# Relative attention with the four heads as the innermost index

## The diff under test

The tiles P, Lq, Lk, Bq, Bk, Bd, the tables and the bands in DRAM get the head as innermost index. A row of four heads is then one piece in every transfer. The products with Bk, P and Bd as stationary operand, `maximum`, `end_sums` and the write of P step over four elements (16 bytes). P is stored once for a group, by two transfers in place of four, and the order of SyncE's work in a step changes. The product that adds the second key tile to the first query tile's scores writes queries 64 to 111 (48 columns of weights) in place of all 112.

```diff
-        P = [r.sb(f"P{w}", [TP, NA, 4, T]) for w in range(2)]
-        Lk = [[r.sb(f"Lk{w}{t}", [TP, 4, LEN_K[t]]) for t in range(NA)] for w in range(2)]
-        Bk = [r.sb(f"Bk{w}", [TP, NA, 4, T]) for w in range(4)]
+        P = [r.sb(f"P{w}", [TP, NA, T, 4]) for w in range(2)]
+        Lk = [[r.sb(f"Lk{w}{t}", [TP, LEN_K[t], 4]) for t in range(NA)] for w in range(2)]
+        Bk = [r.sb(f"Bk{w}", [TP, NA, T, 4]) for w in range(4)]
...
-                    diag = bands[w][1][t].rearrange("h (p w) -> p h w", w=BAND_ROW[1][t] + 1)
-                    sp.dma_start(diag[:, :, c0:c0 + LEN_K[t]], Lk[w][t][:, :, :]).then_inc(kband_stored[w].sem, 16)
+                    diag = bands[w][1][t].rearrange("(p w) -> p w", p=TP)
+                    sp.dma_start(diag[:, 4 * c0:4 * (c0 + LEN_K[t])], Lk[w][t][:, :, :].rearrange("p m h -> p (m h)")).then_inc(kband_stored[w].sem, 16)
...
-                    rows = bands[w][1][t][:, 0:TP * row].rearrange("h (p w) -> p h w", w=row)
-                    sp.dma_start(Bk[b][:, t, :, lo:hi], rows[:, :, 64:64 + hi - lo]).then_inc(kbias_loaded[b].sem, 16)
+                    rows = bands[w][1][t][0:TP * row * 4].rearrange("(p w) -> p w", p=TP)
+                    sp.dma_start(Bk[b][:, t, lo:hi, :].rearrange("p j h -> p (j h)"), rows[:, 4 * 64:4 * (64 + hi - lo)]).then_inc(kbias_loaded[b].sem, 16)
...
-            def store_p(it, G, p):
+            def store_p(it, G):
                 w = G % 2
-                sp.wait_ge(exp_done.sem, exp_done.at(it, 2 * G + p))
+                sp.wait_ge(exp_done.sem, exp_done.at(it, 2 * G + 1))
...
             def step(it, g, p, have):
-                if have(g):
-                    store_p(it, g, p)
                 if p == 0:
+                    if have(g + 2):
+                        store_q_band(it, g + 2)
                     if have(g - 1):
                         load_pband(it, g - 1)
                     if have(g + 2):
-                        store_q_band(it, g + 2)
                         load_k_bias(it, g + 2)
                 else:
+                    if have(g):
+                        store_p(it, g)
                     if have(g + 3):
                         store_k_band(it, g + 3)
...
-                        h, c1 = 2 * p + i, (32, TP)[a]
-                        nc.tensor.matmul(S[i][:, a, 0:TP], Bk[b][:, 0, h, a * TP:(a + 1) * TP], ident[:TP, :TP],
+                        h, c1, r0 = 2 * p + i, (32, TP)[a], (64, 0)[a]
+                        nc.tensor.matmul(S[i][:, a, 0:TP], Bk[b][:, 0, a * TP:(a + 1) * TP, h], ident[:TP, :TP],
                                          start=False, stop=False, skip_group_check=True)
-                        ins = nc.tensor.matmul(S[i][:, a, TP:TP + c1], Bk[b][:, 1, h, a * TP:(a + 1) * TP], ident[:TP, 0:c1],
+                        ins = nc.tensor.matmul(S[i][r0:TP, a, TP:TP + c1], Bk[b][:, 1, r0 + a * TP:(a + 1) * TP, h], ident[:TP, 0:c1],
                                                start=False, stop=True, skip_group_check=True)
...
-                            ins = nc.tensor.transpose(PTp[i][:, t, a * TP:(a + 1) * TP], P[G % 2][:, a, 2 * p + i, t * TP:(t + 1) * TP],
+                            ins = nc.tensor.transpose(PTp[i][:, t, a * TP:(a + 1) * TP], P[G % 2][:, a, t * TP:(t + 1) * TP, 2 * p + i],
...
-                        ins = nc.tensor.transpose(Bt[:NBUCK, i, a * TP:(a + 1) * TP], Bd[G % 2][:, a, 2 * p + i, 0:NBUCK], ident[:TP, :TP])
+                        ins = nc.tensor.transpose(Bt[:NBUCK, i, a * TP:(a + 1) * TP], Bd[G % 2][:, a, 0:NBUCK, 2 * p + i], ident[:TP, :TP])
...
-                nc.scalar.activation(P[w][:, a, h, :], Z[u][:, :], ACT.Exp, scale=-1.0, bias=nmax[:, u:u + 1],
+                nc.scalar.activation(P[w][:, a, :, h], Z[u][:, :], ACT.Exp, scale=-1.0, bias=nmax[:, u:u + 1],
...
-                        out=Z[u][:, :], in0=S[i][:, a, 0:T], in1=Bq[b][:, a, 2 * p + i, :], scale=1.0, scalar=-NEG,
+                        out=Z[u][:, :], in0=S[i][:, a, 0:T], in1=Bq[b][:, a, :, 2 * p + i], scale=1.0, scalar=-NEG,
...
-                        out=junk[u][:, 0:LEFT[a]], in0=P[G % 2][:, a, h, 0:LEFT[a]], in1=left[:, a, 0:LEFT[a]], scale=1.0,
+                        out=junk[u][:, 0:LEFT[a]], in0=P[G % 2][:, a, 0:LEFT[a], h], in1=left[:, a, 0:LEFT[a]], scale=1.0,
```

More of the change, by code:

```diff
@@ L625, in relative_attention @@
         left = r.sb("left", [TP, NA, T])
-        zero = r.sb("zero", [TP, 4, 337])
+        zero = r.sb("zero", [TP, 4 * 337])
         none = r.sb("none", [TP, 1])
         raw = [[r.sb(f"raw{s}{g}", [128, 4, 64]) for g in range(HG)] for s in range(2)]
-        tabq = [[r.sb(f"tabq{a}{g}", [128, 4, R62]) for g in range(HG)] for a in range(NA)]
-        tabk = [r.sb(f"tabk{g}", [128, 4, R62]) for g in range(HG)]
+        tabq = [[r.sb(f"tabq{a}{g}", [128, R62, 4]) for g in range(HG)] for a in range(NA)]
+        tabk = [r.sb(f"tabk{g}", [128, R62, 4]) for g in range(HG)]
         end_q = [r.sb(f"end_q{g}", [128, 1]) for g in range(HG)]
@@ L638, in relative_attention @@
         vs = [r.sb(f"v{w}", [TP, NA, 128]) for w in range(4)]
-        P = [r.sb(f"P{w}", [TP, NA, 4, T]) for w in range(2)]
-        Lq = [[r.sb(f"Lq{w}{a}", [TP, 4, LEN_Q[a]]) for a in range(NA)] for w in range(2)]
-        Lk = [[r.sb(f"Lk{w}{t}", [TP, 4, LEN_K[t]]) for t in range(NA)] for w in range(2)]
-        Bq = [r.sb(f"Bq{w}", [TP, NA, 4, T]) for w in range(4)]
-        Bk = [r.sb(f"Bk{w}", [TP, NA, 4, T]) for w in range(4)]
-        Bd = [r.sb(f"Bd{w}", [TP, NA, 4, 64]) for w in range(2)]
+        P = [r.sb(f"P{w}", [TP, NA, T, 4]) for w in range(2)]
+        Lq = [[r.sb(f"Lq{w}{a}", [TP, LEN_Q[a], 4]) for a in range(NA)] for w in range(2)]
+        Lk = [[r.sb(f"Lk{w}{t}", [TP, LEN_K[t], 4]) for t in range(NA)] for w in range(2)]
+        Bq = [r.sb(f"Bq{w}", [TP, NA, T, 4]) for w in range(4)]
+        Bk = [r.sb(f"Bk{w}", [TP, NA, T, 4]) for w in range(4)]
+        Bd = [r.sb(f"Bd{w}", [TP, NA, 64, 4]) for w in range(2)]
         sums = [r.sb(f"sums{w}", [TP, NA, 4]) for w in range(4)]
@@ L670, in relative_attention @@
         kbias_loaded, qbias_loaded = by_four("kbias_loaded", 32), by_four("qbias_loaded", 32)
-        p_stored, pband_loaded = by_two("p_stored", 64), by_two("pband_loaded", 32)
+        p_stored, pband_loaded = by_two("p_stored", 32), by_two("pband_loaded", 32)
         out_stored = by_two("out_stored", 16, False)
@@ L698, in _ @@
                     for a in range(NA):
-                        sp.dma_start(bands[w][s][a].rearrange("h (p w) -> p h w", p=TP), zero[:, :, 0:BAND_ROW[s][a] + 1]).then_inc(zeroed, 16)
+                        sp.dma_start(bands[w][s][a].rearrange("(p w) -> p w", p=TP), zero[:, 0:4 * (BAND_ROW[s][a] + 1)]).then_inc(zeroed, 16)
             for w in range(2):
                 for a in range(NA):
-                    sp.dma_start(pband[w][a].rearrange("h (p w) -> p h w", p=TP), zero[:, :, 0:PROW + 1]).then_inc(zeroed, 16)
+                    sp.dma_start(pband[w][a].rearrange("(p w) -> p w", p=TP), zero[:, 0:4 * (PROW + 1)]).then_inc(zeroed, 16)
             sp.dma_start(left[:, :, :], consts["left"]).then_inc(fixed_loaded, 16)
@@ L729, in store_q_band @@
                     c0 = a * TP + LOW_Q[a] - WIN[a][0] + 111
-                    diag = bands[w][0][a].rearrange("h (p w) -> p h w", w=BAND_ROW[0][a] + 1)
-                    sp.dma_start(diag[:, :, c0:c0 + LEN_Q[a]], Lq[w][a][:, :, :]).then_inc(qband_stored[w].sem, 16)
+                    diag = bands[w][0][a].rearrange("(p w) -> p w", p=TP)
+                    sp.dma_start(diag[:, 4 * c0:4 * (c0 + LEN_Q[a])], Lq[w][a][:, :, :].rearrange("p m h -> p (m h)")).then_inc(qband_stored[w].sem, 16)
             def load_k_bias(it, G):
@@ L751, in load_q_bias @@
                     row, (lo, hi) = BAND_ROW[0][a], WIN[a]
-                    rows = bands[w][0][a][:, 0:TP * row].rearrange("h (p w) -> p h w", w=row)
-                    sp.dma_start(Bq[b][:, a, :, lo:hi], rows[:, :, 111:111 + hi - lo]).then_inc(qbias_loaded[b].sem, 16)
-            def store_p(it, G, p):
+                    rows = bands[w][0][a][0:TP * row * 4].rearrange("(p w) -> p w", p=TP)
+                    sp.dma_start(Bq[b][:, a, lo:hi, :].rearrange("p j h -> p (j h)"), rows[:, 4 * 111:4 * (111 + hi - lo)]).then_inc(qbias_loaded[b].sem, 16)
+            def store_p(it, G):
                 w = G % 2
-                sp.wait_ge(exp_done.sem, exp_done.at(it, 2 * G + p))
+                sp.wait_ge(exp_done.sem, exp_done.at(it, 2 * G + 1))
                 sp.nop(nofuse=True)
@@ L761, in store_p @@
                 for a in range(NA):
-                    rows = pband[w][a][:, 0:TP * PROW].rearrange("h (p w) -> p h w", w=PROW)
+                    rows = pband[w][a][0:TP * PROW * 4].rearrange("(p w) -> p w", p=TP)
                     c0 = HALF if a == 0 else 0
-                    sp.dma_start(rows[:, 2 * p:2 * p + 2, c0:c0 + NEAR], P[w][:, a, 2 * p:2 * p + 2, WIN[a][0]:WIN[a][1]]
```

(29 more changed lines are left out.)

## The program it belongs to

```python
q, k, v = (qkv[0] * scale, qkv[1], qkv[2])
attn = jnp.einsum('bhid,bhjd->bhij', q, k)
idx = rp[None, None]                     # bucket of j - i, 0..62
qL = jnp.einsum('bhid,hdm->bhim', q, rpe_k_table)
attn = attn + jnp.take_along_axis(qL, idx, axis=-1)
kL = jnp.einsum('bhjd,hdm->bhjm', k * scale, rpe_q_table)
attn = attn + jnp.swapaxes(jnp.take_along_axis(kL, idx, axis=-1), 2, 3)
attn = jax.nn.softmax(attn, axis=-1)
out = jnp.einsum('bhij,bhjd->bhid', attn, v)
S = segment_sum(attn, rp)                # per query and bucket
out = out + jnp.einsum('inbh,hnd->bhid', S, rpe_v_table)
```

## Baseline

| what | number |
|---|---|
| median of 3 runs | 6631.68 us (6620.91 to 6634.73) |
| the profiled execution | 6639.2 us, span 6637.6 us |
| PE, PEld (weight loads) busy over the span | 85%, 62% |
| DVE, ACT, POOL busy over the span | 41%, 33%, 13% |
| DMA packets over the span | 803632, of which under 512 B 296876 |
| DMA, mean over the span | 122 GB/s |
| DMA, 100 to 800 us | 201 GB/s, 203313 packets, of which under 512 B 39116 |

### One profiled run, no edit

How to read it: one execution, slowest core, us unless ns; L and a number is a source line. 1 busy time by engine, 2 the same in 40 slices (tenths; PEclk the granted TensorE clock), 3 DMA queues, 4 the chain that set the end, 5 groups by cost and what they waited for, 6 DMA issues and landing times. The chain is left out here.

```text
span 6637.6 us, 123252 instructions
## 1 busy us (share of the span) xinstructions
PE 5623.3 (85%) x40156; PEld 4100.7 (62%) x40156; DVE 2696.5 (41%) x6989; ACT 2176.7 (33%) x5028; POOL 849.0 (13%) x1208
## 2 busy tenths in 40 slices
PE   9799654998579999949888799999996888965995
PEld 7466343666357777737555377777774666734774
DVE  1344443665311111134553366666663534530003
ACT  0355232554111111102552255555552214611110
POOL 1343132000210000012101100000000011002001
PEclk9899776999789999979999899999998989977998
DMA  3999365554222122133542456555653234423334
GB/s 105 226 250 247 110 179 141 124 121 112 63 98 97 65 96 80 75 119 98 120 104 98 120 132 138 137 131 135 140 124 91 75 92 103 95 78 116 144 144 146
DMA packets 803632, 808.11 MB, mean 122 GB/s; under 512 B 296876, under 2 KB 629936, under 8 KB 795280
## 3 DMA queue, kind: packets, MB, share of 16 engines
q1 hardware_dynamic: 722880, 611.40, 35.7%
q0 software_dynamic: 68832, 173.59, 9.2%
q10 hardware_dynamic: 11760, 21.11, 0.9%
HBM read 589.98 MB, written 215.65 MB: 121 GB/s over the span
## 5 line engine op out<-in xcount | busy, mean ns | idle before, releaser
L1522 DVE TENSOR_REDUCE rec_nmax<-rec_S 112x1 f32<-112x1024 f32 x512 | 627.1, 1225 | 360.2 <-PE rec_S L1357 360.2
L1845 PE MATMUL exp_ring<-exp_hT,exp_w 128*128 128x280 f32 x3072 | 731.8, 400 | 12.7 <-DVE exp_hT L1906 7.9
L1830 PE MATMUL exp_ring<-exp_xT,exp_w 128*128 128x280 f32 x3072 | 730.3, 400 | 4.5 <-DVE exp_o L1922 3.4
L1845 PEld LDWEIGHTS exp_ring<-exp_hT,exp_w 128*128 128x128 f32 x3072 | 581.2, 190 | 158.2 <-DVE exp_hT L1906 9.9
L1830 PEld LDWEIGHTS exp_ring<-exp_xT,exp_w 128*128 128x128 f32 x3072 | 583.9, 191 | 146.7 <-issue 4.5
L1464 ACT ACTIVATE rec_PT<-rec_ST 128x896 f32<-128x896 f32 x512 | 469.9, 918 | 404.2 <-PE rec_ST L1385 404.2
L1398 PE MATMUL rec_O<-rec_PT,rec_V 128*33 128x112 f32 x8192 | 492.8, 262 | 0.0
L1398 PEld LDWEIGHTS rec_O<-rec_PT,rec_V 128*33 128x33 f32 x8192 | 369.7, 111 | 126.6 <-issue 100.0
L1382 PE MATMUL rec_ST<-rec_Q,rec_K 96*128 96x224 bf16 x2048 | 439.0, 261 | 0.5 <-ACT rec_Q L1471 0.5
L1385 PE MATMUL rec_ST<-rec_Q,rec_K 98*128 98x224 bf16 x2048 | 436.5, 260 | 0.0
L381 PE MATMUL out_front<-out_wz,out_zT 128*112 128x512 f32 x768 | 371.5, 642 | 25.2 <-DMA out_fw<-in_xq 20.2
(11 more groups left out here) (342 smaller groups left out, 9619.9 us busy)
## 6 DMA issues: line engine op xcount, KB each, us to landing
exp_w<-in_w SPq DMA_DIRECT2D x64, 1024.0 KB, 9.0
rec_K<-scr_pk_h SPq DMA_DIRECT2D x192, 256.0 KB, 4.5
rec_V<-scr_pv SPq DMA_DIRECT2D x64, 528.0 KB
exp_w<-in_fc SPq DMA_DIRECT2D x32, 1024.0 KB, 8.7
exp_w<-in_pj SPq DMA_DIRECT2D x32, 1024.0 KB, 13.0
rec_K<-scr_pk_m SPq DMA_DIRECT2D x128, 256.0 KB, 5.0
xat_K<-scr_ck_h SPq DMA_DIRECT2D x96, 187.5 KB, 3.8
out_z<-scr_ctx SPq DMA_DIRECT2D x80, 224.0 KB, 5.2
```

What stands on the lines that cost most here:

```text
L1522: nc.vector.tensor_reduce(nmax[n % 2][:, turn:turn + 1], S[0][:, :, 0:ncb], mybir.AxisListType.XY, ALU.max, negate=True).then_inc(max_done ...
L1830: ins = nc.tensor.matmul(bank[:, :hc], w1s[:, c, f * 128:(f + 1) * 128], xT[:, c, s * hc:(s + 1) * hc], start=(c == 0), stop=(c == C - 1))
L1845: ins = nc.tensor.matmul(bank[:, :hc], w2s[:, f, c * 128:(c + 1) * 128], hT[:, f, s * hc:(s + 1) * hc], start=(f == 0), stop=(f == FC - 1))
```

## Forecast, written ahead of the run

Saturated transfers were taken to bound the relative attention, with TensorE close under them. Relieved transfers return 54 us and zero filling a few, less some 20 us for strided loads: about 37 us, so 6595 us, range 6560 to 6740.

## Measured

New time over old: 1.0202, so slower.

The kernel after takes 6763.03 us (median of 4 runs, 6756.34 to 6778.66) against 6630.85 us: ratio 1.0202, 95% interval 1.0188 to 1.0217. It is 132 us slower, where 6595 us was forecast.

A forecast was written before the change was run, and what follows sets the result against it.

The forecast's parts named there:

- the transfers were relieved: Relative attention: longer rows cut the main queue's time by about 15%, a group falls from 14.4 to 12.5 us, TensorE binds.
- the 54 us that the prediction reckoned: Relative attention: the most that relieved transfers can return, 1.7 us a group over 32 groups.
- the strided loads eat a part of the gain, some 20 us: Relative attention: 16-byte steps in 40 products a group, or 80 weight loads, take back some 20 us.
- The rival: TensorE in relative attention: each strided load takes 0.07 us more, 5.6 us a group against 1.7 returned, about 6755 us; slower 0.40.
- VectorE and ScalarE had room: Relative attention: both engines are about half busy, so they have room for reads in steps of 16 bytes.

## Review

### Why the prediction was wrong

It forecast 6595 us, faster; the kernel became 132 us slower, 6763 us, outside its range.

**The main cause is the weight loads of the key bias Bk, which TensorE now reads in steps of 16 bytes.** With all of TensorE's weight loads close together, and everything else as changed, the kernel took 6609.9 us. (This kernel and the ones below read wrong pairs, or zeros for P, so they are timings and not kernels to use.) With the loads stepped and nothing else changed, the old kernel took 6769.3 us. With Bk stepped and the loads of P and Bd close together the changed kernel took 6760.4 us.

**Right: the transfers were relieved.** The step was that longer rows make the transfers cheap enough for TensorE to bind. The main queue's rate rose from 14.4 to 18.7 GB/s an engine, TensorE's wait for the key tile (32.6 us) no longer stands in its list of waits, and once the loads were close together and the corner product (second key tile, first query tile) was 112 queries wide as in the old kernel, the stage, from the start of the first step to that of the last, took 404.6 us in place of 448.4 us. That kernel took 6591.9 us, near the forecast. So the forecast's gain existed, and the new reads ate it. No run tells the longer rows from the new order of the transfers, which came with them. The most that could come back was less than the 54 us that the prediction reckoned: it took 6.37 us for both halves of a group, but the half that also turns the inverse sums takes 6.56 us, so TensorE needs 12.9 us a group and not 12.7, and 1.5 us a group, 48 us, was the bound.

**The failed step: "the strided loads eat a part of the gain, some 20 us".** It had no row under it. The changed kernel's stage took 583.2 us, against 404.6 us with close loads and the old corner: the stepped loads cost 179 us, against 44 us returned. The cost has two terms.

- *The loads themselves.* At full clock one load and product with Bk take 0.216 us in place of 0.11. A whole step takes 8.26 us (356.60 to 364.86) where the kernel with close loads and the old corner takes 6.37 us; 1.73 of the 1.89 us lie in the products with Bk, 0.16 in those with P and Bd. Over 63 steps, 119 us.
- *The clock, which the prediction did not have.* In the changed kernel the granted clock between 360 and 460 us was 0.86, in stretches at 0.50 (1.2 GHz), after TensorE had run the slow loads of Bk; with close loads it was 1.00. The zeros that stood for P there do not explain it, as with zeros and stepped Bk it was 0.86 and 0.87. What is left of the 179 us is 60 us. Four steps give nearly the same: they take 37.53 us where four at full clock would take 33.4 us (8.26 for two, 0.19 more for the two that also turn the inverse sums), 1.03 us a step, 65 us over 63 steps.

These are starts of steps in the changed kernel, from the timeline of TensorE:

```profile
356.60 0.63 PE L955 MATMUL att_S<-att_kT,att_q 32*112 32x224 f32 x4
...
364.86 0.64 PE L955 MATMUL att_S<-att_kT,att_q 32*112 32x224 f32 x4
...
374.41 0.64 PE L955 MATMUL att_S<-att_kT,att_q 32*112 32x224 f32 x4
...
384.11 0.63 PE L955 MATMUL att_S<-att_kT,att_q 32*112 32x224 f32 x4
...
394.13 0.63 PE L955 MATMUL att_S<-att_kT,att_q 32*112 32x224 f32 x4
```

8.26 us, then 9.55, 9.70 and 10.02: of these four steps one runs at full clock throughout. The stage as a whole, first step at 215.54 and last at 798.77 us, took 135 us more than before (583.2 against 448.4 us). It starts 6 us earlier, as the bands are filled with zeros faster (6.6 us from issue to landing in place of 9.1), which leaves 129 of the 132 us measured.

**The rival was nearest in time, by the wrong parts.** It said 0.07 us more for each of 80 loads a group, 5.6 us, and 6755 us. The trace has 56 such loads a group and not 80, as a product is shown with two loads and a turn with one. The 32 with Bk carry 0.11 us each, 3.5 us a group; the 24 that turn P and Bd carry 0.3 us together at full clock; the clock carries the rest. By the loads alone the kernel would have lost some 70 us, so the near match in time is luck.

The Trainium skill, page "SBUF — State Buffer", section "Specifications (TRN2)", says that SBUF has lines of 16 bytes, needs two hits or more per line for full bandwidth, and that each cross to a new line costs. A step of 16 bytes is one hit per line. The trace agrees for Bk (0.11 to 0.216 us), for the maximum (389 to 557 ns) and for P's write (473 to 693 ns); the loads that turn P hardly follow each other more slowly (0.096 to 0.105 us from start to start). There the measurement decides.

The Trainium skill, page "TensorE: Matmul & The Clock Gate", section "Part 1: The HAM clock gate", says that a monitor sets TensorE's clock by how busy the array has been. The traces agree that the clock moves between two levels, but the profile showed TensorE busy 100 of 100 us both where it was granted 0.86 and where it was granted 1.00. So the busy share that a profile shows does not tell which of the two will come.

**The corner product was not priced.** Writing 48 queries in place of 112 moved the time by 0.2 us in the changed kernel (6763.0 and 6763.2 us), which is nothing in the spread of its runs. With close loads it cost 18 us (6609.9 and 6591.9 us). The load is shorter, but the products no longer follow as closely: the eight loads and products with Bk in that half of the scores took 1.16 us in place of 0.90. Both the number of columns and the partitions written changed, and no run separates them.

**VectorE and ScalarE had room, as said.** Their stepped accesses did take longer, but with them close together again the changed kernel took 6772.3 us, no better.

What stays open: why a stepped load is slow ahead of a product and hardly slower ahead of a turn; what in the slow loads of Bk brings the clock down, as TensorE is shown busy either way; and why the gain in the stage with close loads and the old corner, 44 us and a start 5 us earlier, shows as 35 us in the medians and 41 us in the two profiled executions.

### What to carry to other kernels

When a layout is changed to lengthen transfers, list every engine that reads the tile and price the new step on the one that has no room: here 12.9 of 14.4 us a group were TensorE's, and the relieved transfers were worth 44 us against 179 us. Lay a tile that is the stationary operand of products with its free elements together, or time the stepped load first: with Bk stepped and P and Bd close, nearly the whole loss remained. A smaller product need not be a cheaper one where loads and products overlap: look at the distance between starts.

### What the runs showed of the hardware that was not expected

- Weight loads of 112 float32 columns in steps of 16 bytes: 0.216 us from start to start with Bk as operand of a product, against 0.11 us close together; as operand of a transpose 0.105 against 0.096 us. All at full clock.
- TensorE shown busy without a gap was granted 0.86 or 0.87 of its clock when bound by stepped loads of Bk, with the real P and with zeros for it, and 1.00 with close loads. The two kernels with close loads both had zeros for P.
- Rows four times as long moved 19.0 GB/s an engine at 279 GB/s in all (360 to 460 us, close loads and old corner), the short ones 14.4 at 252 GB/s.
- VectorE's maximum over 224 elements took 557 ns with its second operand in steps of 16 bytes, 389 ns close; ScalarE's write of 224 took 693 against 473 ns.
- A product whose 48 columns of weights write partitions 64 to 111 of the scores starts later behind its neighbour than one with 112: 0.37 us from the 112-wide pair ahead of it (403.75 to 404.12) against 0.28 us (398.49 to 398.77), with close loads.
